# Two small-head attentions rewritten: scores in both orientations, turned probabilities from exp, fp32 values in column groups

**Profiler page.** The page is one execution under the profiler, slowest core; times in us unless marked ns, Lnnn a source line. Parts: engine busy times, 40 slices in busy tenths (PEclk is TensorE's granted clock), DMA queues, the critical chain, the costliest instruction groups (busy, mean ns, idle before and its releaser), DMA issues. The chain is left out here.

```text
span 1704.1 us, 24979 instructions
## 1 busy us (share of the span) xinstructions
PE 1262.8 (74%) x7926; PEld 975.4 (57%) x7926; DVE 912.1 (54%) x2108; ACT 773.6 (45%) x1792; POOL 370.3 (22%) x725
## 2 busy tenths in 40 slices
PE   6366762773978595666666997888389999999967
PEld 3244441552445483344445886777367878888756
DVE  6377752444657645789976446666333332332234
ACT  4367731662432241666653336676243333333323
POOL 2000003552015400000001404555113434333110
PEclk9689985886889697878887999999789999999988
DMA  9411103562000000211102605876400000000000
GB/s 294 164 54 53 56 3 110 164 190 75 1 1 0 1 1 1 107 50 46 46 24 93 202 32 208 303 279 226 173 13 1 1 1 1 0 0 1 1 1 25
DMA packets 73542, 127.86 MB, mean 75 GB/s; under 512 B 12512, under 2 KB 51248, under 8 KB 69744
## 3 DMA queue, kind: packets, MB, share of 16 engines
q1 hardware_dynamic: 69712, 116.39, 20.3%
q0 software_dynamic: 3744, 10.39, 1.6%
HBM read 102.77 MB, written 23.99 MB: 74 GB/s over the span
## 5 line engine op out<-in xcount | busy, mean ns | idle before, releaser
L363 PE MATMUL psum<-ident,layer_attention_work 128*128 128x128 f32 x640 | 142.1, 327 | 89.9 <-DVE layer_attention_work L482 82.8
L363 PEld LDWEIGHTS psum<-ident,layer_attention_work 128*128 128x128 f32 x640 | 78.7, 158 | 153.4 <-ACT layer_attention_work L426 74.6
L476 DVE TENSOR_REDUCE layer_attention_work<-psum 128x1 f32<-128x128 f32 (+3 forms) x256 | 125.2, 489 | 60.5 <-PE psum L356 55.2
L436 ACT ACTIVATE layer_attention_work<-psum 128x128 f16<-128x128 f32 (+3 forms) x256 | 111.8, 437 | 91.7 <-PE psum L373 90.3
L426 ACT ACTIVATE layer_attention_work<-psum,layer_attention_work 128x128 f32<-128x128 f32 (+3 forms) x256 | 134.2, 524 | 38.2 <-DVE layer_attention_work L476 37.8
L2342 ACT ACTIVATE layer_attention_probs<-psum 128x512 f32<-128x512 f32 x128 | 76.4, 597 | 159.4 <-PE psum L2282 156.8
L2293 PEld LDWEIGHTS psum<-layer_attention_kv,layer_attention_probs 128*128 128x128 f32 x1024 | 133.2, 191 | 16.1 <-issue 5.2
L2293 PE MATMUL psum<-layer_attention_kv,layer_attention_probs 128*128 128x129 f32 x1024 | 135.7, 276 | 1.9 <-DVE layer_attention_o_tok L2399 1.6
L2282 PE MATMUL psum<-layer_attention_qT,layer_attention_kT 128*128 128x512 f32 x384 | 129.9, 446 | 1.4 <-DVE layer_attention_kT L2385 1.4
L938 PE MATMUL psum<-layer_experts_gu_parts,layer_experts_row_parts 128*128 128x512 f32 (+2 forms) x552 | 126.6, 375 | 1.0 <-DVE layer_experts_gu_parts L748 1.0
L482 DVE TENSOR_TENSOR layer_attention_work<-psum,layer_attention_work 128x128 f16<-128x128 f32 (+3 forms) x256 | 123.6, 483 | 5.5 <-ACT layer_attention_work L436 3.5
(11 more groups left out here) (343 smaller groups left out, 2752.4 us busy)
## 6 DMA issues: line engine op xcount, KB each, us to landing
arena<-in_l_gu SPq DMA_DIRECT2D x25, 1280.0 KB, 7.2
arena<-in_l_down SPq DMA_DIRECT2D x25, 640.0 KB
layer_attention_big<-qk_parts SPq DMA_DIRECT2D x128, 96.0 KB
layer_experts_ring<-in_l_gu SPq DMA_DIRECT2D x23, 352.0 KB, 3.3
qk_parts<-layer_attention_big SPq DMA_DIRECT2D x8, 768.0 KB, 8.4
grouped_rows<-layer_attention_blank SPq DMA_DIRECT2D x2, 3059.0 KB, 22.6
layer_experts_work<-grouped_rows SPq DMA_DIRECT2D x46, 128.0 KB, 4.0
layer_attention_big<-qk_parts SPq DMA_DIRECT2D x64, 64.0 KB
```

Source lines behind the costliest of these rows:

```text
L363: last = pe.transpose(T_BANKS[k % 2][:, m * P:(m + 1) * P], probs[:, k % 2, m * P:(m + 1) * P], c.ident)
L436: act.activation(hi[:, k % 2, 0:n], T_BANKS[k % 2][:, 0:n], ACT.Copy)\
L476: dve.tensor_reduce(negmax[:, at], S, AX.X, ALU.max, negate=True)\
```

**Old kernel.**

| what | value |
|---|---|
| median of 3 executions | 1717.94 us (1709.68 to 1720.74) |
| the profiled execution | 1705.83 us, span 1704.1 us |
| busy PE / DVE / ACT / GpSimd | 1262.8 / 912.1 / 773.6 / 370.3 us |
| loop of layer 0's attention | about 66 to 229 us of the span |
| loop of layer 2's attention | about 705 to 888 us of the span |

**Computes.**

```python
q = (x @ Wq).reshape(b, s, 16, 16).transpose(0, 2, 1, 3)     # k and v alike
scores = jnp.einsum('bhqd,bhkd->bhqk', q, k)
scores = jnp.where(causal, scores, -jnp.inf)
attn = softmax(scores / sqrt(16), axis=-1)
ctx = jnp.einsum('bhqk,bhkd->bqhd', attn, v).reshape(b, s, D)
return ctx @ Wo + bo
```

**Patch.** Work goes by groups of four heads and one sequence, eight groups to an attention, in a pipeline of three steps that is unrolled. A group has ten banks of 512 columns. PE makes scores with queries on the partitions, from which only the maximum is taken; it makes them again with keys on the partitions, adds the mask, and subtracts each query's maximum by matmuls of 128 columns, so that ACT's exp gives turned probabilities at once. The values, padded to 32 columns with a column of ones for the row sums, are fp32 matmuls into four groups of 32 columns of the array. A group is loaded by 24 transfers, in a ring of three. In layer 2 DVE multiplies the band in both orientations. Other weights and the prefill are issued after the loads of layer 0's last group, two weights of layer 3 at the start of that layer, and GpSimd makes more constants at the start. Of the diff, the lines that it removes (they stand above), memory layout, the copies of the values and the output projection are left out.

```diff
+HEADS4 = 4
+STEPS_PER_GROUP = 10
+STACK_RING = 3
+VW = 32
...
+    GROUPS = [(b, hg) for b in range(BATCH) for hg in range(NH // HEADS4)]
+    NG = len(GROUPS)
...
+    S_BANKS, ST_BANKS, C_BANK, T_BANK = c.bank[0:2], c.bank[2:6], c.bank[6], c.bank[7]
...
+    def steps_of(j):
+        first = SPG // 2 * (j // 2)
+        if j % 2 == 0:
+            return [(first, "A"), (first + 1, "B")]
+        return [(first + 2, "A"), (first + 3, "B"), (first + 4, "C")]
+    BLOCKS_OF = {"A": [(0, 0)], "B": [(1, 0), (3, 384)], "C": [(2, 0)]}
+    QTILES_OF = {"A": [(3, 0)], "B": [(0, 0), (2, 128)], "C": [(1, 0)]}
...
+    pair_of = lambda j, kind: [(j - 1, 0), (j, 256)] if kind == "C" else [(j, 0)]
...
+            def load_group(g):
+                b, hg = GROUPS[g]
+                if g >= STACK_RING:
+                    sp.wait_ge(s["st_main"], SPG * (g - STACK_RING + 1))
                 for a in range(2):
                     for i in range(PARTS3):
                         n = min(PARTS3, 8 - PARTS3 * i)
...
+                        rows = c.parts_dram[a][:, hg * HEADS4 * HD:(hg + 1) * HEADS4 * HD,
+                                               b * SEQ:(b + 1) * SEQ]
+                        src = rows[0:n] if a == 0 else rows[i:i + 1].to_broadcast([n, HEADS4 * HD, SEQ])
                         at = i * PARTS3 * HD
...
+                        for j in range(HEADS4):
+                            sp.dma_start(stacked[at:at + n * HD, g % STACK_RING, j, a, :],
+                                         src[:, j * HD:(j + 1) * HD, :])\
+                                .then_inc(stack_loaded[g % STACK_RING], 16)
             for a in range(2):
                 store_parts(0, a)
             sp.wait_ge(s["stored"], 16 * 2)
...
+            for g in range(2):
+                load_group(g)
             for m in range(1, DC):
                 for a in range(2):
                     store_parts(m, a)
             sp.wait_ge(s["stored"], 16 * 2 * DC)
...
+            for g in range(2, NG):
+                load_group(g)
+            late_loads(sp)
...
+        @block.gpsimd
+        def _(pool):
+            pool.memset(v32[:, :, :, HD:VW], 0.0).then_inc(s["zeroed"], 1)
+            pool.memset(m_parts, 0.0)
+            pool.wait_ge(s["zeroed"], 1)
+            pool.memset(v32[:, :, :, HD:HD + 1], 1.0).then_inc(s["v_padded"], 1)
...
+            def scores(g, j):
+                r = g % STACK_RING
+                if j == 0:
+                    pe.wait_ge(stack_loaded[r], 16 * LOADS * (g // STACK_RING + 1))
+                for step, kind in steps_of(j):
+                    at = SPG * g + step
+                    if at >= 2:
+                        pe.wait_ge(s["max_done"], at - 1)
+                    S = S_BANKS[at % 2]
+                    for jj, off in pair_of(j, kind):
+                        for i, col in QTILES_OF[kind]:
+                            lo, n = off + col, (i + 1) * P
+                            pe.matmul(S[:, lo:lo + n], stacked[:, r, jj, 0, i * P:(i + 1) * P],
+                                      stacked[:, r, jj, 1, 0:n], start=True, stop=False)
+                            last = pe.matmul(S[:, lo + i * P:lo + n], c.identb, c.causal,
+                                             start=False, stop=True)
+                    last.then_inc(s["s_ready"], 1)
+            def turned_scores(g, j):
+                r = g % STACK_RING
+                for step, kind in steps_of(j):
+                    at = SPG * g + step
+                    if at >= 4:
+                        pe.wait_ge(s["exp_done"], at - 3)
+                    ST = ST_BANKS[at % 4]
+                    first = True
+                    for jj, off in pair_of(j, kind):
+                        for m, col in BLOCKS_OF[kind]:
+                            lo, n = off + col, SEQ - m * P
+                            pe.matmul(ST[:, lo:lo + n], stacked[:, r, jj, 1, m * P:(m + 1) * P],
+                                      stacked[:, r, jj, 0, m * P:SEQ], start=first, stop=False,
+                                      skip_group_check=True)
+                            last = pe.matmul(ST[:, lo:lo + P], c.identb, c.causalT, start=False,
+                                             stop=False, skip_group_check=True)
+                            first = False
+                    last.then_inc(s["st_main"], 1)
+            def less_maximum(g, j):
+                for step, kind in steps_of(j):
+                    at = SPG * g + step
+                    if band:
+                        pe.wait_ge(s["st_banded"], at + 1)
+                    ST = ST_BANKS[at % 4]
+                    for jj, off in pair_of(j, kind):
+                        for m, col in BLOCKS_OF[kind]:
+                            for i in range(m, SEQT):
+                                lo = off + col + (i - m) * P
+                                last = pe.matmul(ST[:, lo:lo + P], c.pick[:, jj * SEQT + i, :],
+                                                 m_rows[:, g % 2, :], start=False, stop=True,
+                                                 skip_group_check=True)
+                    last.then_inc(s["st_ready"], 1)
+            def turn_maximum(g):
+                pe.wait_ge(s["m_split"], g + 1)
+                if g >= 3:
+                    pe.wait_ge(s["ctx_ready"], g - 2)
+                pe.matmul(T_BANK[:, 0:P], m_parts, c.identb, start=True, stop=True)\
+                    .then_inc(s["m_turned"], 1)
+            def values(g, m):
+                b, hg = GROUPS[g]
+                if m == 0:
+                    pe.wait_ge(s["exp_done"], SPG * (g + 1))
+                    if g >= 1:
+                        pe.wait_ge(s["ctx_copied"], g)
+                n = SEQ - m * P
+                for j in range(HEADS4):
+                    last = pe.matmul(C_BANK[j * VW:(j + 1) * VW, m * P:SEQ],
+                                     v32[:, b * SEQT + m, hg * HEADS4 + j, :],
+                                     pt[:, g % 2, j, PT_AT[m]:PT_AT[m] + n], start=(m == 0),
+                                     stop=(m == SEQT - 1), skip_group_check=True,
+                                     tile_position=(0, j * VW))
+                if m == SEQT - 1:
+                    last.then_inc(s["pv_done"], 1)
+            def turn_context(g):
+                pe.wait_ge(s["ctx_copied"], g + 1)
+                if g + 2 < NG:
+                    pe.wait_ge(s["m_copied"], g + 3)
+                elif g >= 1:
+                    pe.wait_ge(s["ctx_ready"], g)
+                for i in range(SEQT):
+                    last = pe.transpose(T_BANK[:, i * P:(i + 1) * P], ctxs[:, i * P:(i + 1) * P], c.ident)
+                last.then_inc(s["ctx_turned"], 1)
...
+            for step in range(NG + 2):
+                for j in range(HEADS4):
+                    if 1 <= step <= NG:
+                        turned_scores(step - 1, j)
+                    if step < NG:
+                        scores(step, j)
+                    if step >= 2:
+                        values(step - 2, j)
+                    if 1 <= step <= NG:
+                        if j == 0:
+                            turn_maximum(step - 1)
+                            pe.wait_ge(s["m_copied"], step)
+                        less_maximum(step - 1, j)
+                    if j == 1 and step >= 3:
+                        turn_context(step - 3)
+            turn_context(NG - 1)
...
+            def copy_maximum(g):
+                act.wait_ge(s["m_turned"], g + 1)
+                act.activation(m_rows[:, g % 2, :], T_BANK[:, 0:P], ACT.Copy).then_inc(s["m_copied"], 1)
+            def exp(g, j):
+                for step, kind in steps_of(j):
+                    at = SPG * g + step
+                    act.wait_ge(s["st_ready"], at + 1)
+                    if at == 0:
+                        act.wait_ge(s["stored"], 16 * 2 * DC)
+                    if g >= 2 and step == 0:
+                        act.wait_ge(s["pv_done"], g - 1)
+                    if kind == "C":
+                        into = pt[:, g % 2, j - 1:j + 1, 1024:1280]
+                        got = ST_BANKS[at % 4][:, :].rearrange("p (j n) -> p j n", j=2)
+                    else:
+                        into = pt[:, g % 2, j, (0 if kind == "A" else 512):(512 if kind == "A" else 1024)]
+                        got = ST_BANKS[at % 4][:, :]
+                    act.activation(into, got, ACT.Exp).then_inc(s["exp_done"], 1)
+            def copy_context(g):
+                act.wait_ge(s["pv_done"], g + 1)
+                if g >= 1:
+                    act.wait_ge(s["ctx_turned"], g)
+                act.activation(ctxs, C_BANK[:, :], ACT.Copy).then_inc(s["ctx_copied"], 1)
+            for step in range(NG + 2):
+                for j in range(HEADS4):
+                    if 1 <= step <= NG:
+                        if j == 0:
+                            copy_maximum(step - 1)
+                        exp(step - 1, j)
```

(180 more changed lines are left out.)

120 lines of the change are left out of this document (41 added, 79 removed).

**Outcome.** The edit saved 0.56% of the run time.

The kernel after takes 1703.0 us (median of 16 executions), the kernel before 1711.97 us on the same chips: a ratio of 0.9944, with a 95% interval of 0.9919 to 0.9968. That is a gain of some 9 us, inside the range and in the case "within 1%". The two profiled executions lie closer together, 1705.42 us after and 1705.83 us before. The marks of the work show where time was gained and lost.

The account below looks back on a forecast made before the run. SyncE's load issues were expected to bind both attention loops. Layer 0 about -8, layer 2 about -3 and layer 3 +8 us summed to nearly nothing: 1715 us, between 1655 and 1760.

Parts of the forecast that it names:

- within 1%: Whole kernel: the case that its time changes by no more than 1% either way, chance 0.32.
- faster by over 1%: Whole kernel: the case that the change makes it more than 1% faster, chance 0.38.
- A load issue costs 0.73 us whatever its size, and a group needs 24, 17.5 us.: Attention loops of layers 0 and 2: SyncE's load issues were expected to bind, 17.5 us per group, 140 for eight.
- With waits a step is 15 to 20 us.: Attention loops of layers 0 and 2: one pipeline step from the work of ACT, DVE and PE, waits included.
- two prices for the values: PE's fp32 value matmuls, 5,120 columns per group: 9.2 us if the four column groups run in turn, 2.3 if together.
- Each loop takes about 170 to 180 us: Attention loops of layers 0 and 2: SyncE's issues for eight groups, 140 us, plus three steps of fill and drain.
- deferring weights and prefill gives layer 0 some 12 us: Start of layer 0: issuing weights and prefill later gives back some 12 us of its late start.
- constants cost about 6: Start of layer 0: GpSimd's extra constants, two selects of 2,048 columns and a memset, hold the layer back by about 6 us.
- layer 0 about -8: Layer 0's term in the sum: about 8 us less than before.
- Layer 2 about -3.: Layer 2's term in the sum: about 3 us less than before.
- Layer 3 waits for 1.3 MB of weights, about 8: Start of layer 3: it now waits for weights loaded there, adding about 8 us to the sum.
- The rival named there: Both attention loops: cheaper half-size load issues and column groups together, step 13 us, loops lose 40 us, kernel 1650 us.

**Why the prediction was right.**

The kernel was forecast at 1715 us, between 1655 and 1760, as a change worth nearly nothing; it measured 1703.0 us, a ratio of 0.9944 (0.9919 to 0.9968). The main cause is the one forecast as far as it names the loads: the new loop is set by 24 loads per group of heads that pass one after another, 17.65 us per step in the trace of the kernel after. With the same bytes in 11 loads per group the kernel took 1620.16 us, and with 24 loads shared between SyncE and GpSimd 1634.54 us; in both a step of layer 0 is 14.54 us. The attention that the change brings is thus worth 68 to 83 us more than it showed, and the path of the loads hid it. Two things were not as forecast. Within that path the last word was not SyncE's issue but the rows on the DMA engines, and the two are so close that the number came out all the same. And the sum did not follow from its own terms. The time was right in part by luck. The case given the most chance, faster by over 1%, did not come.

- **"A load issue costs 0.73 us whatever its size, and a group needs 24, 17.5 us."** The number was right for this kernel: 144 issues took 103.53 us, and a step 17.65 us. That SyncE's issue is what binds was not quite right. 24 issues without a pause took 16.85 us, and in each loop SyncE had to pause for PE (1.4 us in layer 0). The rows of 1 KB meanwhile followed each other almost without a gap, with 2.9 DMA engines busy on average. The mean DMA share of 0.19 is thus about three of 16 engines always at work. An estimate from the trace's 46 ns per row, with 16 rows of a load on each engine that it uses, is 0.736 us per load and 17.66 us for 24. No run changed the rows or the issues alone, so what either is worth by itself is not shown; both changed kernels relieve both. "Whatever its size" did not hold either: loads of four heads at once were issued in 0.443 and 0.426 us (medians).
- **"With waits a step is 15 to 20 us."** For the engines without the loads this was a little high. Where loads come in time a step of layer 0 is 14.54 us, with PE busy 25.5 us of two steps. Of the two prices for the values, 9.2 us per group in turn or 2.3 together, the second was near: they take 2.7 us. One tile of keys for four heads, four fp32 matmuls of 512 columns into four column groups, takes 1.0 us. The row is from the kernel after:

```profile
208.08 1.06 PE L408 MATMUL psum<-layer_attention_big,layer_attention_qkv 128*32 128x512 f32 x8 [1.05 <-ACT layer_attention_work L504]
209.08 0.23 PE L397 MATMUL psum<-identb,layer_attention_work 128*128 128x128 bf16 x1
```

PE's next matmul starts 1.00 us later. One fp32 matmul of 512 columns alone takes 0.92 us here (two halves of 0.46 us in the projections, 13.77 us for 30), so the four ran side by side. The Trainium skill has this in "TensorEngine Tiling (Array Packing)", section Tiling Modes: "Tiles operate independently". The trace agrees, with 1.00 us for the four.
- **"Each loop takes about 170 to 180 us; deferring weights and prefill gives layer 0 some 12 us, constants cost about 6: layer 0 about -8."** The result was near, -8.9 us at the gate, but the terms do not add up to it: 170 to 180 us against some 163 before is +7 to +17, and with -12 and +6 that is +1 to +11. Two errors made up for this. The loop took 163.2 us, 1.0 less than the 164.2 before. It was forecast with eight groups of loads, 140 us, but from its first scores on only seven are left to come, and the last group's scores started 131 us after the first's; 33 us more went to the end. The deferral was half sized: with it alone in the kernel before, the first scores came 24.2 us earlier. Of these 6.0 were left (60.8 instead of 66.8 us). The rest went to the first group, which is complete only after its 24 loads, 13 us later by the forecast, and to GpSimd's constants, two selects of 2.00 us and a memset of 1.79 us. PE's first transpose starts at 18.25 us instead of 12.86, 5.4 us later:

```profile
3.29 1.79 POOL L2833 MEMSET pick<- 128x2048 bf16 x1
...
5.79 2.00 POOL L2841 TENSOR_SCALAR_AFFINE_SELECT pick<-pick 128x2048 bf16<-128x2048 bf16 x1
7.93 2.00 POOL L2845 TENSOR_SCALAR_AFFINE_SELECT pick<-pick 128x2048 bf16<-128x2048 bf16 x1
```

- **"Layer 2 about -3."** This term was mis-sized: -11.3 us. The later first scores were nearly as forecast (11 us, 716.4 instead of 705.4, where 17.5 instead of 4.4 us makes 13). From there to the first output matmul the loop took 164.2 us, where 170 to 180 was forecast and 184.1 was measured before, again with seven groups to come and not eight: 131 us to the last group's scores and 34 us to the end.
- **"Layer 3 waits for 1.3 MB of weights, about 8."** This was right in kind and measured 10.8: from the first issue of the layer to its first scores 34.7 us before (1222.20 to 1256.89) and 45.5 us after (1210.89 to 1256.40). ACT waits for the two weights that the change loads there, and PE waits for ACT: 5.6 us of the 10.8 are lost up to the first projection and 5.2 after it, at a lower granted clock. PE's timeline of the kernel after, then of the kernel before:

```profile
1219.51 0.58 PE L2135 MATMUL psum<-_attention_ternary_small,ones 128*128 128x2 f32 x2 [27.08 <-ACT ttention_ternary_scratch L2129]
...
1224.46 2.07 PE L2341 MATMUL psum<-arena,xnT 128*128 128x128 f32 x8 [0.69 <-ACT xnT L150]
```

```profile
1230.16 1.16 PE L2240 MATMUL psum<-arena,xnT 128*128 128x128 f32 x8 [0.69 <-ACT xnT L150]
```

The stretch of these projections after, and before (the last three numbers are the granted clock, the DMA share and GB/s):

```profile
1219.00:1245.00 26.00, 21.34 (x66) 14.21 (x66) 2.25 (x4) 7.97 (x23) 0.00 (x0) 0.61 0.34 144
```

```profile
1225.00:1250.00 25.00, 16.89 (x73) 11.48 (x74) 9.40 (x28) 7.67 (x22) 0.00 (x0) 0.84 0.48 191
```

The same eight matmuls take 2.07 us after and 1.16 us before; the granted clock of the stretch is 0.61 instead of 0.84, and PE had stood idle for 27.08 us shortly ahead of it, before for 21.63. The other traces bear it out: with the deferral alone in the kernel before, where these two weights are loaded early, the same stretch takes 34.7 us, and in the two kernels with fewer or shared loads, which load them at the layer's start, 45.5 and 45.2. The kernel after with these two loads alone moved was not run.

Layer 0 with -8.9, layer 2 with -11.3 and layer 3 with +10.8 make -9.4 us; the medians differ by 9.0. The forecast had -3 by the same three terms. The sum leaves out the 9.2 us by which the stretch from the gate to layer 2 was longer in the one trace after (433.5 instead of 424.3 us, most of it at a granted clock of 0.75 instead of 0.85). Five traces of five kernels put it between 423.2 and 433.5 us, so it is taken as varying by itself, which is not shown for the medians.

The rival named there, both loops 40 us shorter by cheaper issues and column groups that run together, ending at 1650 us, did not come with this kernel: the column groups ran together, but a half-size load took 0.678 us to issue (median) instead of 0.730. With 11 loads per group it came: the loops took 129.2 and 134.8 us, 35.0 and 49.3 less than before, and the kernel 1620.16 us.

**What to carry to other kernels.**

Count the transfers that one queue has to pass per step and multiply by the duration of one, before counting bytes. Take both durations from the trace, that of the issue and that of the rows on the engines that the transfer uses: here 24 x 0.70 us of issues and 24 x 0.736 us of rows lay close together, at 61 GB/s. A low mean share of the DMA engines does not say that transfers are quick: 0.19 was about three of 16 engines without a pause. Loads that feed a loop can be laid out in DRAM so that fewer and larger transfers fill a step's buffer, or be shared with an idle engine's queue; that was worth 83 and 68 us here. When a rewriting of the arithmetic moves little, try the parts of the change that move only loads by themselves: in this kernel the deferral alone had the same ratio, 0.9944, as the whole, though it gained all of it in layer 0.

**What the runs showed of the hardware.**

- The issue did not take longer with more rows. In the kernel after a load of 48 or 32 rows of 1 KB took 0.678 us to issue (median). With four heads in one transfer, loads of 192 or 128 such rows took 0.443 us and loads of 64 rows 0.426 us in the 11-load kernel (ns, min/median/max):

```profile
L290 SPq DMA_DIRECT2D layer_attention_big<-qk_parts x48: 302/443/1289, 43.9 to 746.4; - x48
...
L295 SPq DMA_DIRECT2D layer_attention_big<-qk_parts x128: 303/426/1856, 45.3 to 750.2; - x128
```

  Why the longer transfers are issued faster was not tried. They also had more rows under way at once: mostly ten and more in a burst, against two to four at nearly all times in the kernel after.
- A row of 1 KB kept a DMA engine busy for 46 ns (median, kernel after, 95 to 180 us), and rows of 24 loads per step kept 2.9 engines of 16 busy without a pause at 61 GB/s.
- Sharing the loads of a group between SyncE and GpSimd as issuers gave 68 us (1703.0 to 1634.54). The Trainium skill, in "DMA: Bandwidth & Descriptors", section Issuing engines are not separate DMA queues, says that this only saves the sequencer's time, "which is usually small relative to the DMA itself". Here that time was not small: 24 issues took 16.85 us, beside an estimated 17.66 us for the rows of 24 loads of 32 and 48 KB. How much of the 68 us is the sequencer's time is not shown, since GpSimd's loads also ran on a queue of their own and in other packets.
- In layer 0's loop, where PE waits for loads, the granted clock was 0.60 to 1.00 by stretches of 17 to 18 us. Where loads came in time, in the 11-load kernel, it was 0.79 from 66 to 80 us and 1.00 (2.4 GHz) in every stretch from 80 us on, with PE busy 12 to 13 of 14 to 15 us.
